# Cross attention: the three bf16 parts of queries and keys go to DRAM once a side, and the stacks are loaded in three pieces that repeat rows

## The edit

Each part of q and of k is written to DRAM once (6 writes a pair in place of 12), and each half of each stack is loaded by three DMAs (12 a pair in place of 4). For q the first piece is part 0 three times, the second part 1 twice, by a source pattern with stride 0 on its outermost dimension; for k the pieces are parts 0 to 2, parts 0 to 1, part 0. The waits count the new numbers. The bytes loaded into the stacks, 384 KB a side and half, are the same.

```diff
-    COPIES = tuple(sum(side.count(n) for side in SLOTS) for n in range(3))
-    WRITES = 2 + 1 + (1 if masked else 0)
-    rows_in_dram = nc.dram_tensor(f"{tag}_rows_of_pairs", [B // 2, 2, R, 2 * HL], BF16).ap()
+    RUNS = ((0, 3, (0, 0, 0)), (3, 2, (1, 1)), (5, 1, (2,))), ((0, 3, (0, 1, 2)), (3, 2, (0, 1)), (5, 1, (0,)))
+    LOADS = sum(len(side) for side in RUNS)
+    COPIES = (2, 2, 2)
+    WRITES = LOADS + 1 + (1 if masked else 0)
+    rows_in_dram = nc.dram_tensor(f"{tag}_rows_of_pairs", [B // 2, 2, 3, D, 2 * HL], BF16).ap()
...
         def rows_out(eng, m, n):
             for side in range(2):
-                for j in range(6):
-                    if SLOTS[side][j] == n:
-                        dst = rows_in_dram[m, side, j * D:(j + 1) * D, :].rearrange("d (h c) -> (d h) c", h=H)
-                        eng.dma_start(dst, parts[m % 2][:, n, side, :, :].rearrange("p b t -> p (b t)")).then_inc(parts_out[n], 16)
+                dst = rows_in_dram[m, side, n].rearrange("d (h c) -> (d h) c", h=H)
+                eng.dma_start(dst, parts[m % 2][:, n, side, :, :].rearrange("p b t -> p (b t)")).then_inc(parts_out[n], 16)
 
         def rows_in(eng, m, half):
             r, cols = m % RING, slice(half * HL, (half + 1) * HL)
             for side in range(2):
-                eng.dma_start((qs, ks)[side][r][0:R, cols], rows_in_dram[m, side, :, cols]).then_inc((stacked, stacked_b)[half][r], 16)
+                for first, count, parts_of in RUNS[side]:
+                    dst = (qs, ks)[side][r][first * D:(first + count) * D, cols]
+                    if parts_of[0] == parts_of[-1]:
+                        source = rows_in_dram[m, side, parts_of[0], :, cols].unsqueeze(0).to_broadcast([count, D, HL])
+                    else:
+                        source = rows_in_dram[m, side, 0:count, :, cols]
+                    eng.dma_start(dst, source).then_inc((stacked, stacked_b)[half][r], 16)
...
-                                pe.wait_ge(stacked_b[s // 2 % RING], (s // 2 // RING + 1) * 16 * 2)
+                                pe.wait_ge(stacked_b[s // 2 % RING], (s // 2 // RING + 1) * 16 * LOADS)
```

## What the kernel has to compute

```
q = (x  @ Wq.T + bq)  -> heads          # float32
k = (ctx @ Wk.T + bk) -> heads          # float32
s = q @ k.T / sqrt(D)                   # D = 128 / heads
s = where(mask, s, -1e4)                # L3 alone
out = softmax(s) @ v @ Wo.T + bo
```

## The kernel as it stood

| | |
|---|---|
| time, median of 3 runs | 1383.72 us (1383.22 to 1383.97) |
| the profiled execution's own time | 1385.68 us |
| its span in the trace | 1383.9 us |
| PE, DVE, ACT, POOL busy | 80%, 72%, 47%, 47% of the span |
| L_rows_of_pairs<-L_parts, writes of both layers | x96, 128.0 KB each |
| L_qs and L_ks<-L_rows_of_pairs, loads of both layers | x16 and x16, 384.0 KB each |
| median us from issue to landing of these | 1.9; 5.0 and 6.5 |

### Profiler output for the unedited kernel

The page is one execution under the profiler, slowest core; times in us unless marked ns, Lnnn a source line. Parts: engine busy times, 40 slices in busy tenths (PEclk is TensorE's granted clock), DMA queues, the critical chain, the costliest instruction groups (busy, mean ns, idle before and its releaser), DMA issues. The chain is left out here.

```text
span 1383.9 us, 20663 instructions
## 1 busy us (share of the span) xinstructions
PE 1112.4 (80%) x6684; PEld 814.9 (59%) x6684; DVE 996.0 (72%) x2652; ACT 656.6 (47%) x1498; POOL 656.6 (47%) x812
## 2 busy tenths in 40 slices
PE   3783479999999779999945776745888768899997
PEld 3561256777777567888833443533454456788886
DVE  3547746676767569999866674366788569999987
ACT  1334646666666343444443444234566554344543
POOL 1211026677777678666633223541121178466664
PEclk9886779999999979999967998957999968899999
DMA  5170000000000001111115330016552021111112
GB/s 149 35 241 0 5 28 1 1 1 2 1 1 1 1 8 54 49 51 46 46 33 178 108 87 1 1 34 143 127 127 51 2 61 61 42 31 43 39 36 64
DMA packets 51118, 68.93 MB, mean 50 GB/s; under 512 B 9107, under 2 KB 33504, under 8 KB 50199
## 3 DMA queue, kind: packets, MB, share of 16 engines
q1 hardware_dynamic: 49671, 67.36, 17.0%
q10 hardware_dynamic: 1344, 0.30, 0.1%
HBM read 53.17 MB, written 14.17 MB: 49 GB/s over the span
## 5 line engine op out<-in xcount | busy, mean ns | idle before, releaser
L1268 POOL CAST e_h_high<-e_h 128x512 fp32r<-128x512 f32 x288 | 258.2, 926 | 134.3 <-ACT e_h L1439 131.5
L1334 DVE TENSOR_TENSOR e_h_low<-e_h,e_h_high 128x512 fp32r<-128x512 f32 x288 | 253.2, 936 | 21.8 <-POOL e_h_high L1268 13.5
L1439 ACT ACTIVATE e_h<-bank,w_L_b 128x512 f32<-128x512 f32 x160 | 108.6, 690 | 117.7 <-PE bank L1463 117.6
L2114 ACT ACTIVATE L_prob<-bank 128x512 f32<-128x512 f32 x192 | 111.1, 601 | 87.5 <-PE bank L2248 70.8
L2026 DVE TENSOR_REDUCE L_nmax<-bank 128x2 f32<-128x512 f32 x192 | 125.0, 679 | 35.3 <-PE bank L2232 35.3
L1061 ACT ACTIVATE ca_prob<-ca_sm,ca_mx 128x128 f32<-128x128 f32 (+1 forms) x256 | 113.6, 448 | 59.7 <-DVE ca_mx L974 59.6
L912 POOL TENSOR_SCALAR ca_prob<-ca_prob,ca_rden 128x128 f32<-128x128 f32 x128 | 78.0, 610 | 101.1 <-DVE ca_rden L984 101.1
L1439 ACT ACTIVATE e_h<-bank 128x512 f32<-128x512 f32 x128 | 76.4, 599 | 100.3 <-PE bank L1463 93.0
L1461 PE MATMUL bank<-e_x_high,e_first_high 128*128 128x512 f32 x288 | 116.9, 406 | 2.6 <-ACT e_h L1439 2.6
L913 POOL TENSOR_SCALAR ca_prob<-ca_prob,ca_rden 128x256 f32<-128x256 f32 x128 | 118.9, 929 | 0.0
L1462 PE MATMUL bank<-e_x_low,e_first_high 128*128 128x512 f32 x288 | 116.1, 403 | 0.0
(11 more groups left out here) (363 smaller groups left out, 2403.9 us busy)
## 6 DMA issues: line engine op xcount, KB each, us to landing
e_gate_row<-e_gate_rows SPq DMA_DIRECT2D x64, 256.0 KB, 3.1
L_rows_of_pairs<-L_parts SPq DMA_DIRECT2D x96, 128.0 KB, 1.9
L_qs<-L_rows_of_pairs SPq DMA_DIRECT2D x16, 384.0 KB, 5.0
L_ks<-L_rows_of_pairs SPq DMA_DIRECT2D x16, 384.0 KB, 6.5
e_raw<-in_L_W SPq DMA_DIRECT2D x20, 256.0 KB, 3.1
e_raw<-in_L_up_w SPq DMA_DIRECT2D x8, 256.0 KB, 6.4
e_raw<-in_L_down_w SPq DMA_DIRECT2D x8, 256.0 KB, 6.3
L_ctxT<-in_ctxT SPq DMA_DIRECT2D x2, 768.0 KB, 5.2
```

The lines of the kernel that those rows point to most:

```text
L1268: nc.gpsimd.tensor_copy(h_high[n % 2][:, c, :], h[n % 2][:, c, :]).then_inc(high_r, 1)
L1334: nc.vector.tensor_tensor(h_low[n % 2][:, c, :], h[n % 2][:, c, :], as_f32(h_high[n % 2][:, c, :]), ALU.subtract).then_inc(low_r, 1)
L1439: nc.scalar.activation(h[n % 2][:, c, :], k.bank[UPS[(4 * n + c) % NU]][:], act_fn, bias=w["L3_b1"][:, u:u + 1] if bias else 0.0).then_inc ...
```

## Measured

The kernel now needs 3.3% more time.

The kernel after takes 1429.43 us (median, 1428.41 to 1429.88), the kernel before 1383.47 us beside it: ratio 1.0331, 95% interval [1.0313, 1.0349], so 46 us slower. The profiled spans are 1383.9 and 1428.1 us.

A forecast was written before the change was run, and what follows sets the result against it. TensorE's wait for the first pair's stacks was taken as the bound. Earlier loads less added issues saved 1.5 to 2.5 us a layer (1379.5 us if spread); with slower loads on few engines, about +14 us: 1398 us, between 1378 and 1422.

The forecast's parts named there:

- the repeated pieces run on few DMA engines: Loads of repeated pieces in both cross attentions: each dealt over three or two DMA engines, 64 KB on each.
- Elsewhere the transfers are hidden: Beyond the first pair's stacks (TensorE idle 4.18 us in L2, 5.92 in L3), transfers cost nothing at first.
- The shorter write phase: Start of both cross attentions: six writes of the first pair removed, so loads start about 2.7 us earlier.
- The longer issue: SyncE's loads: eight more issues of 0.33 us or more, about 1.3 us more before a half is issued.
- The rate of an engine: DMA engines during loads: 18.6 GB/s each in L2, 8.6 in L3; busiest engine's half 8.6 us, 9 to 18.
- The start of the layers: L2: first half some 2 us later, second costing 5 us more; L3: 0 to 20 us lost, partly at later pairs.

## Review

### Why the prediction was wrong in size

It forecast 1398 us, within 1378 to 1422; measured were 1429.43 us against 1383.47. Slower was right, and so was the reason given for it, that the repeated pieces run on few DMA engines. But the loss was three times the forecast, 46 us for 14, because its largest part stood in no term of the sum.

**The main cause.** q's stack pieces are loaded with a source pattern whose outermost dimension is 3 or 2, and each such DMA runs on three or two of the 16 DMA engines. While no compute engine works, the DMA share (how busy the 16 engines are on average) is 0.18 to 0.07, as much as three engines down to one, at 28 to 59 GB/s in all. With q loaded block by block instead, the same rows read again and six more DMAs a pair, the kernel took 1393.73 us, and 1379.71 with the last layer, whose blocks have only eight rows, left as it was. With nothing read twice but these dimensions kept, it took 1435.07. So it is the dimensions, not the repeats and not the number of DMAs. The packet records of the traces show the engines more directly: the first piece has three packets in flight at a time. Each DMA also leaves 4-byte packets. Twelve loads with outermost dimension 3 and twelve with 2, added to the kernel before, left 60 of them: three and two each. The Trainium skill, "DMA: Bandwidth & Descriptors", under "Why a DMA increments its semaphore by 16 and not by 1", says that the number of engines is the largest up to 16 that divides the slowest dimension of both patterns. The traces agree: by these packets, and by a share of 0.51 with blocks of eight rows.

**"Elsewhere the transfers are hidden": the step that failed.** The prediction counted waits for the stacks alone, those of the first pairs and some at later ones, and put nothing down for any other transfer. The later stacks did stay hidden: of 17.5 us of waits for stacks 16.8 are at the two starts. What became visible was another transfer: the row maxima, 3 or 6 KB each, which ScalarE's queue sends into three rows of q's stack and which TensorE needs for the second score matmul a few microseconds later. They are sent in the same stretch as a later pair's loads. TensorE's waits for them went from 10.2 to 41.1 us, 30.9 us of a loss of 46. Two extra loads of the repeated kind after each half of the later pairs, added to the kernel before, did this by themselves: 43.0 us of such waits, stacks as punctual as before (9.8 us of waits for 10.1), 1422.07 us against 1384.06. With the repeated pieces for the first pairs alone the kernel took 1402.19 us, so that the later pairs bring some 27 us.

How the small transfer comes late can be read from the packet records of ScalarE's queue. Undisturbed, the first data packet starts 1.4 us after the start of the issue and the last 0.8 to 0.9 us later. In the stretch where TensorE restarted at 765.63 us, issue began at 757.75, the first data packet started at 762.98 and the last at 765.02; before the change these were 754.76, 757.03 and 757.44, with the restart at 758.30. From 763.8 on the small packets come one or two at a time every 0.16 us, which is the time of one 4096-byte packet of the loads: they take turns with the backlog. Over all 32 times that maxima rows are sent, the time from issue to the last packet adds up to 124.7 us, before to 80.4: 44 us more. So the data themselves are late. Each of the 64 DMAs leaves three 4-byte packets, so it uses three engines. What holds the first packet back for up to 6 us stays open (the engines' backlog, or the making of the packets behind those of SyncE's loads), and maxima rows on other engines were not tried. The same page of the Trainium skill, under "Queues, rings and completion order", has a DMA's semaphore count land only after every earlier write of that engine, whatever its queue. That would make a count late although its data are there; in this stretch TensorE restarted 0.60 us after the last packet began, before the change 0.84 us, so the lateness lies ahead of it.

**The shorter write phase.** The forecast was that the loads start about 2.7 us earlier. In the first of the two layers they started 4.7 us after the first write in place of 7.2, so this was nearly right. It is worth little in the end: with loads spread over 16 engines in that layer, and the other layer as before, the kernel was 0.24% faster, interval 0.1 to 0.4%.

**The longer issue.** The forecast was about 1.3 us more for a half, from 0.33 us an issue. In the first layer a half took SyncE 3.6 us to issue in place of 0.8, so 2.8 us more: three pieces of q took 1.99 us, three of k 1.53.

**The rate of an engine.** The forecast was 18.6 GB/s an engine, from 298 GB/s over 16 engines. During the waits 44 GB/s at a share of 1.9 engines are 23, 59 at 2.6 are 23, and 50 at 2.9 are 17: near. In the second layer the prediction also allowed 8.6 GB/s an engine, from 137 GB/s over 16. There the few engines were as fast as in the first layer (42 GB/s at a share of 0.11 between 1000.0 and 1004.2 us, 24 an engine), so the slower end of that estimate did not apply.

**The start of the layers.** The forecast for the first layer was 2 us for the first half and 5 for the second. The wait for the first half rose from 4.18 to 8.61 us, so by 4.4; the second half stalled TensorE for 0.34 us. In the second layer the wait rose from 5.92 to 8.16 us. That layer was given 0 to 20 us in all; some 25 us arose in it, mostly in the waits for maxima rows, which went from 3.3 to 20.5 us there. Taking the repeated pieces out of the first pairs too was worth 8.5 us.

**The clock.** A term that was left out: TensorE's granted clock falls to 0.50, its lower level, during the waits, when TensorE does nothing, and the matmuls after them are slower: two score matmuls took 0.61 us right after the wait that ended at 765.63, 0.38 us at 757.76 before it. The two groups of score matmuls went from 285 and 280 ns each to 300 and 297, and TensorE's busy time from 1112.4 to 1121.4 us, 9 us more for the same 6684 matmuls. Waits (38.3 us more) and this make 47 us, against 44 us of longer span; the two overlap other waits in part.

### What to carry to other kernels

Before a load is written with a broadcast or a gap in its source, look at the outermost dimension of both sides: in these runs 3, 2 or 8 outermost put the whole transfer on that many DMA engines, also with 192 KB to move. Put a dimension of 16 or a multiple outermost, or, where a block has 16 rows, issue one DMA a block: here that won back 36 of the 46 us, with the longer issue paid. And when a bulk transfer that "is hidden anyway" becomes slower, ask which small transfer with a short deadline runs at the same time: here the later bulk loads stayed hidden, and the growth of the waits for the small ones is two thirds of the loss.

### What was not expected of the hardware

A 3 KB DMA from another queue took 7.9 us from the start of its issues to TensorE's restart (757.75 to 765.63) beside loads on two or three engines; before, the same step took 3.5 us (754.76 to 758.30), although the DMA share was 0.79 between 753 and 756 us. So a high share over all engines hurt a small transfer less than a backlog on a few of them: during the long wait the share was down to 0.18 and less. That the depth of the backlog on single engines sets the delay is the reading that fits these rows; it was not varied by itself.
